# A four-layer metaformer block: order of the state update, and 3x3 weights taken by kernel column

### What does this kernel compute?

```python
xn = _ln_c(x)                              # layer norm over channels
x_top    = _conv(xn, w_top, b_top, 0)      # 1x1, 16 channels
x_center = _conv(xn, w_center, b_center, 0)
x_bottom = _conv(xn, w_bottom, b_bottom, 1)   # 3x3
sp_map = einsum('bnp,bpm->bnm', x_center, x_top)          # scores
sp_map = softmax(sp_map.reshape(bsz, -1), axis=1)         # over the whole map
sp_map = einsum('bnm,bmc->bnc', sp_map, x_bottom)         # mix
x = x + _conv(xn + sp_map, w_out, b_out, 1)               # 3x3
t = tokens(x)
t = t + _L0_ffn_ref(_ln_t(t), gate_w, experts)  # gates, 8 Sinkhorn steps, top-k, 8 experts
```

### Which lines change?

The load of the parameters and of the first 3x3 weights is divided: the first parameters (biases and 1x1 weights), kernel column 0 of `w_bottom`, its columns 1 and 2, the rest of the parameters. Both 3x3 weights are laid out by kernel column in DRAM. GpSimd splits them column by column: all of the first ones, then, once VectorE has the low parts of the first half, columns 0 and 1 of the output ones, column 2 after those of the second half, and the expert weights after the low parts of the first half's mix. TensorE waits for each column of weights by itself. The two dummy matmuls before the scores are gone; the scores stand inside the first convolution before its tap 3, the transposed maximum before tap 8, and its broadcast before tap 1 of the second half. VectorE alternates low parts and `b_center`; it makes all three shift weights after the state of images 0 and 1, where before it made one before the second mix and two before that state.

```diff
-            sp.dma_start(par[:], dram["params"]).then_inc(s["params_loaded"], 16)
-            sp.dma_start(w33[:, 0], dram["w_bottom"]).then_inc(s["wb_loaded"], 16)
+            sp.dma_start(par[:, 0:FIRST_PARAMS], dram["params"][:, 0:FIRST_PARAMS]).then_inc(s["first_params_loaded"], 16)
+            sp.dma_start(w33[:, 0, 0:COLUMN], dram["w_bottom"][:, 0:COLUMN]).then_inc(s["wb_loaded"], 16)
+            sp.dma_start(w33[:, 0, COLUMN:], dram["w_bottom"][:, COLUMN:]).then_inc(s["wb_rest_loaded"], 16)
+            sp.dma_start(par[:, FIRST_PARAMS:], dram["params"][:, FIRST_PARAMS:]).then_inc(s["params_loaded"], 16)
...
+            def split_column(which, dx, done):
+                cols = slice(dx * COLUMN, (dx + 1) * COLUMN)
+                split(w33h[:, which, cols], w33l[:, which, cols], w33[:, which, cols], done, 3 * which + dx + 1)
 
             pool.wait_ge(s["wb_loaded"], 16)
-            split(w33h[:, 0], w33l[:, 0], w33[:, 0], s["wb_split"], 1)
+            split_column(0, 0, s["wb_split"])
+            pool.wait_ge(s["wb_rest_loaded"], 16)
+            split_column(0, 1, s["wb_split"])
+            split_column(0, 2, s["wb_split"])
+            pool.wait_ge(s["wo_loaded"], 16)
+            pool.wait_ge(s["norm_lo"], 1)
+            split_column(1, 0, s["wo_split"])
+            split_column(1, 1, s["wo_split"])
             pool.wait_ge(s["norm_lo"], 2)
-            pool.wait_ge(s["wo_loaded"], 16)
-            split(w33h[:, 1], w33l[:, 1], w33[:, 1], s["wo_split"], 2)
+            split_column(1, 2, s["wo_split"])
             pool.wait_ge(s["we_loaded"], 16)
-            split(weh[:], wel[:], we[:], s["we_split"], 3)
+            pool.wait_ge(s["mix_lo"], 1)
+            split(weh[:], wel[:], we[:], s["we_split"], 7)
...
                         if dy == 0:
+                            pe.wait_ge(split_done, dx + 1)
...
-                        w = (3 * dy + dx) * C
+                        w = t * C
...
-            keep_clock(2, 5)
-            scores()
-            pe.wait_ge(s["wb_split"], 1)
-            conv33(0, xph, xpl, s["shift_hi"], s["shift_lo"], s["norm_hi"], s["norm_lo"], 0, s["bottom_done"],
-                   between={(0, 6): turn_max, (0, 7): spread_max,
+            conv33(0, xph, xpl, s["shift_hi"], s["shift_lo"], s["norm_hi"], s["norm_lo"], 0, s["bottom_done"], s["wb_split"],
+                   between={(0, 3): scores, (0, 8): turn_max, (1, 1): spread_max,
                             (1, 2): lambda: turn_bottom(0), (1, 3): lambda: sum_exp(0), (1, 4): lambda: mix(0)})
...
-            for dx in range(3):
-                shift_low(0, dx)
+            shift_low(0, 0)
+            center_half(0)
+            shift_low(0, 1)
+            center_half(1)
+            shift_low(0, 2)
...
             mix_half(0)
-            shift_weights(0)
+            dve.wait_ge(s["params_loaded"], 16)
...
             mix_half(1)
-            shift_weights(1)
-            shift_weights(2)
             dve.wait_ge(s["out_conv_done"], 1)
             dve.scalar_tensor_tensor(half(x, 0), bank(4), p("b_out"), half(x, 0), ALU.add, ALU.add).then_inc(s["x1_ready"], 1)
+            for j in range(3):
+                shift_weights(j)
             dve.wait_ge(s["out_conv_done"], 2)
```

More of the change, by code:

```diff
@@ L57 @@
 PARAM_COLS = sum(c for _, c in PARAM.values())
+FIRST_PARAMS = PARAM["gate_w"][0]
+COLUMN = 3 * C
 CONST = {}
@@ L82 @@
 SIGNALS = [
-    "x0_loaded", "x1_loaded", "params_loaded", "norm_consts_loaded", "consts_loaded", "wb_loaded", "wo_loaded", "we_loaded", "dft_loaded", "rows_stored", "scores0_in", "scores1_in", "scores2_in", "scores3_in",
+    "x0_loaded", "x1_loaded", "first_params_loaded", "wb_rest_loaded", "params_loaded", "norm_consts_loaded", "consts_loaded", "wb_loaded", "wo_loaded", "we_loaded", "dft_loaded", "rows_stored", "scores0_in", "scores1_in", "scores2_in", "scores3_in",
     "moe1_loaded", "moe2_loaded", "moe3_loaded", "stored",
@@ L451, in _ @@
             keep_clock(4, 5)
-            pe.wait_ge(s["params_loaded"], 16)
+            pe.wait_ge(s["first_params_loaded"], 16)
             for h in range(2):
@@ L458, in _, with conv33 @@
                     last.then_inc(s["proj_done"], 1)
-            def conv33(which, hi, lo, early_hi, early_lo, hi_done, lo_done, n0, done, halves=(0, 1), between={}):
+            def conv33(which, hi, lo, early_hi, early_lo, hi_done, lo_done, n0, done, split_done, halves=(0, 1), between={}):
                 for h in halves:
@@ L574, in early_gates @@
                 gate_tiles((4, 5))
-            pe.wait_ge(s["wo_split"], 1)
-            conv33(1, xph, xpl, s["mix_shift_hi"], s["mix_shift_lo"], s["mix_hi"], s["mix_lo"], 0, s["out_conv_done"], halves=(0,),
+            conv33(1, xph, xpl, s["mix_shift_hi"], s["mix_shift_lo"], s["mix_hi"], s["mix_lo"], 0, s["out_conv_done"], s["wo_split"], halves=(0,),
                    between={(0, 2): lambda: turn_bottom(1), (0, 3): lambda: sum_exp(1), (0, 4): lambda: mix(1)})
@@ L582, in _ @@
             pe.wait_ge(s["normed"], 3)
+            pe.wait_ge(s["params_loaded"], 16)
             gate_tiles(range(4))
@@ L1226, in _, with center_half @@
             norm(0)
-            dve.wait_ge(s["params_loaded"], 16)
-            for h in range(2):
+            dve.wait_ge(s["first_params_loaded"], 16)
+            def center_half(h):
                 dve.wait_ge(s["proj_done"], 2 * h + 2)
@@ L1825, in laid_out @@
         "params": np.concatenate([par[n] for n in PARAM], 1),
-        "w_bottom": a["L0_conv_w_bottom"].transpose(1, 2, 3, 0).reshape(C, 9 * C),
-        "w_out": a["L0_conv_w_out"].transpose(1, 2, 3, 0).reshape(C, 9 * C),
+        "w_bottom": a["L0_conv_w_bottom"].transpose(1, 3, 2, 0).reshape(C, 9 * C),
+        "w_out": a["L0_conv_w_out"].transpose(1, 3, 2, 0).reshape(C, 9 * C),
         "w_experts": a["L0_ffn_experts"].transpose(1, 0, 2).reshape(C, E * C),
```

### What does the profiler show before the change?

The page is one execution under the profiler, slowest core; times in us unless marked ns, Lnnn a source line. Parts: engine busy times, 40 slices in busy tenths (PEclk is TensorE's granted clock), DMA queues, the critical chain, the costliest instruction groups (busy, mean ns, idle before and its releaser), DMA issues.

```text
span 400.5 us, 5142 instructions
## 1 busy us (share of the span) xinstructions
PE 380.7 (95%) x1667; PEld 275.4 (69%) x1667; DVE 260.4 (65%) x570; ACT 290.2 (72%) x516; POOL 153.5 (38%) x126
## 2 busy tenths in 40 slices
PE   8999899989999999999999999999999999989895
PEld 2688666443647677777787767877777777656783
DVE  0846256884351866596764995767957497676776
ACT  4452245946112877987989889999999998887883
POOL 4270000740077629030477774121222356332235
PEclk9999899999999999999999999999999999999998
DMA  8950000000000042802011003034041001120332
GB/s 272 459 177 1 2 0 0 2 0 0 2 1 0 2 143 81 381 29 106 28 52 26 2 30 103 28 106 156 4 131 26 29 26 69 66 62 16 88 99 80
DMA packets 10731, 28.90 MB, mean 72 GB/s; under 512 B 1086, under 2 KB 2238, under 8 KB 10448
## 3 DMA queue, kind: packets, MB, share of 16 engines
q1 hardware_dynamic: 10704, 28.58, 20.8%
HBM read 27.95 MB, written 0.62 MB: 71 GB/s over the span
## 4 chain that ended last, share of the span: by engine, by line
PE 66%; DVE 16%; ACT 15%; issue 3%; POOL 0%; DVEq 0%; POOLq 0%
PE ps L421 16%; PE ps L422 15%; PE ps L423 15%; ACT hidh L1064 4%; ACT ps L1065 4%; PE ps L428 3%; DVE hidl L1426 2%; PE ps L722 2%; PE ps L433 2%; PE ps L661 1%; ACT rstd L951 1%; DVE bot L1343 1%; PE ps L444 1%; ACT rstd L953 1%; DVE small L1342 1%
## 5 line engine op out<-in xcount | busy, mean ns | idle before, releaser
L1426 DVE TENSOR_TENSOR hidl<-ps,hidh 128x512 fp32r<-128x512 f32 x160 | 108.3, 686 | 52.8 <-ACT ps L1065 51.0
L392 POOL TENSOR_TENSOR x<-x,parts 128x512 f32<-128x512 f32 x43 | 56.0, 1303 | 148.1 <-DVE parts L1436 96.9
L421 PE MATMUL ps<-xh,wh_all 128*128 128x512 f32 x160 | 74.3, 464 | 2.2 <-DVE hidl L1426 1.7
L1064 ACT ACTIVATE hidh<-ps,par 128x512 fp32r<-128x512 f32 x96 | 68.1, 710 | 8.5 <-PE ps L423 6.8
L421 PE MATMUL ps<-hidh,wh_all 128*128 128x512 f32 (+1 forms) x162 | 64.3, 397 | 4.4 <-DVE hidl L1426 4.2
L1065 ACT ACTIVATE ps<-ps,par 128x512 f32<-128x512 f32 x96 | 65.4, 682 | 0.0
L422 PE MATMUL ps<-xh,wl_all 128*128 128x512 f32 x160 | 63.4, 396 | 0.0
L422 PE MATMUL ps<-hidh,wl_all 128*128 128x512 f32 (+1 forms) x162 | 63.4, 391 | 0.0
L423 PE MATMUL ps<-hidl,wh_all 128*128 128x512 f32 (+1 forms) x162 | 63.1, 390 | 0.0
L423 PE MATMUL ps<-xl,wh_all 128*128 128x512 f32 x160 | 63.0, 394 | 0.0
L382 POOL TENSOR_TENSOR wl_all<-wa,wh_all 128x512 fp32r<-128x512 f32 x40 | 51.4, 1301 | 3.5
(11 more groups left out here) (252 smaller groups left out, 588.4 us busy)
## 6 DMA issues: line engine op xcount, KB each, us to landing
scores_all<-rows_scratch SPq DMA_DIRECT2D x48, 256.0 KB, 3.4
wa<-in_moe SPq DMA_DIRECT2D x2, 4096.0 KB, 15.8
wa<-in_moe SPq DMA_DIRECT2D x1, 2048.0 KB, 9.1
dft_x<-in_dft_x SPq DMA_DIRECT2D x1, 640.0 KB
dft_o<-in_dft_o SPq DMA_DIRECT2D x1, 640.0 KB
w<-in_w_bottom SPq DMA_DIRECT2D x1, 576.0 KB, 6.2
w<-in_w_out SPq DMA_DIRECT2D x1, 576.0 KB, 8.0
cst<-in_consts SPq DMA_DIRECT2D x1, 512.5 KB, 7.0
```

The lines of the kernel that those rows point to most:

```text
L392: pool.tensor_tensor(half(x, h), half(x, h), parts[:, n % 2, :], ALU.add).then_inc(s["state_added"], 1)
L421: pe.matmul(o, wh, xhi, start=start, stop=False)
L1064: act.activation(hidh[:, n % 2, f, :], sums, func, bias=bias).then_inc(s["hidden_hi_act"], 1)
L1426: dve.tensor_tensor(hidl[:, n % 2, f, :], bank(sums_bank(n, f)), f32(hidh[:, n % 2, f, :]), ALU.subtract).then_inc(s["hidden_lo"], 1)
```

### How long did it take before?

| what | value |
|---|---|
| median of 3 runs | 403.36 us (402.47 to 403.5) |
| profiled execution | 402.61 us, its span 400.5 us |
| TensorE (PE) busy | 380.7 us, 95% |
| VectorE (DVE) busy | 260.4 us, 65% |
| ScalarE (ACT) busy | 290.2 us, 72% |
| GpSimd (POOL) busy | 153.5 us, 38% |
| mean granted clock of TensorE | 0.992 |

### What was expected?

It took the first 56 us to be bound by TensorE and, between its stages, VectorE. From 403.36 us it subtracted 3.5 (gap 1.94 plus slow pace 1.6) and 0.8 (head), giving 399.1 us, range 397.6 to 401.2.

### What happened to the run time?

Faster: a run takes 1.1% less time than it did.

| | before | after |
|---|---|---|
| median, us | 403.43 (6 runs) | 398.86 (6 runs, 398.06 to 404.2) |
| ratio after / before | | 0.9893, 95% interval 0.9865 to 0.9922 |
| profiled execution, us | 402.61, its span 400.5 | 398.06, its span 395.9 |
| TensorE busy | 380.7 us | 378.3 us |
| mean granted clock | 0.992 | 0.999 |

The ratio is 4.3 us of 403.4, between 3.1 and 5.4. Some executions of every kernel have a lower mean clock and take 1 to 7 us longer, and the ratios leave out those more than 1.5% above the fastest of the same kernel (1 of 6 of the kernel after, none of the kernel before), so they are to be read rather than the medians.

The account below looks back on a forecast made before the run.

Parts of the forecast that it names:

- The path in the first 56 us: Up to 56 us the path runs through TensorE and, between its stages, VectorE; time gained there should reach the end.
- The gap before the centering: In the output convolution TensorE idles 1.94 us for the state of images 0 and 1; moving shift weights behind it saves that.
- The slow matmuls behind the gap: Centering and 14 of 15 matmuls after the idle time take 4.14 us, estimated 2.5 at the earlier pace; 1.6 us gained.
- The head: First convolution right behind the projections, scores moved inside: 0.65 us, perhaps 0.2 from the stop before the max broadcast; 0.8 counted.
- The shift weights fit behind the state: Three, about 1.1 us each, fit before image 2's convolution ends, or delay its state by tenths that its centering hides.
- GpSimd's later splits have slack: At the head, column 0 of the weights is split long before 12 us; GpSimd's later splits can wait; no size given.
- The way to no gain: Scores about 1.4 us later delay max, exponentials and mix; TensorE idles inside the first convolution, then runs slowly: 404.5 us; slower 0.05.

Follow-up runs that it names:

- one weight in the split: The kernel after, with one of the three shift weights put back behind the first mix, where GpSimd now splits the expert weights; 1.0006 of the kernel before, 403.22 us.

### Why was the prediction right?

It said 399.1 us, in a range of 397.6 to 401.2, with 0.88 for faster; measured were 398.86 us, 0.9893 of before, which is 4.3 us less (3.1 to 5.4). The main cause is the one it names: TensorE no longer waits 1.94 us in the output convolution for the state of images 0 and 1. That the sum came within 0.3 us is in part luck: one term was too large in the mean, and a gain that was not forecast made up for it. By its terms:

- **The path in the first 56 us runs through TensorE, and time gained there reaches the end.** Right. The first Sinkhorn matmul starts 3.92 us earlier (52.39, before 56.31), and the end 4.6 us.
- **The gap before the centering, 1.94 us.** Right, and the main cause of the gain. VectorE made two shift weights before the state of images 0 and 1, and TensorE idled for it. With the state ahead of them the centering follows the convolution with no idle time. With only this part of the change made, the kernel took 0.9931 of the time before, 2.8 us less (1.7 to 3.8), and the stretch from the end of the norm to the Sinkhorn steps went from 43.86 to 41.97 us, both at full pace.
- **The slow matmuls behind the gap, 1.6 us.** Right for the profile it was read from: the centering to the variance took 4.28 us there and takes 2.62 now, 1.66 less. As a term of the mean time it was too large: it let one profile's clock stand for every execution. A second profile of the same kernel before has the same gap (1.92 us) and a granted clock of 1.00 behind it, and is 1.55 us shorter in that stretch. With seven dummy matmuls in the gap and nothing else changed, the time fell by 0.8 us (0.04 to 1.6). Of 84 further executions of the kernel before, 27 had a mean granted clock of 0.999 or more over the whole kernel; their median is 402.07 us, and the one such execution of the kernel after took 398.06. So about 4.0 us of gain are there with next to no fall of the clock, though the second number is of one execution.
- **The head, 0.8 us: 0.65 from a first convolution right behind the projections, 0.2 from a stop at the broadcast of the maximum.** Right in direction, and by the profiles near in size. From the end of the norm to the first mix it takes 0.54 us less (24.10 - 11.32, before 24.22 - 10.90). The 0.2 is not there: from the matmul before the broadcast to the one behind it, it is 0.64 us in both kernels. With the head's part alone (and the expert weights split early, as before) the stretch was 0.5 us shorter, and the time 1.1 us (-0.2 to 2.4). With only the scores' old place restored in the kernel after, the stretch was 0.7 us longer. The first convolution does start right behind the projections when its low part is there. But GpSimd, which now splits column 2 of the weights when VectorE makes that low part, held it up in some executions, to 1.53 us from 0.76, and TensorE waited up to 0.54 us.
- **The shift weights fit behind the state.** Right. The state of image 2 ends at 43.21, some tenths later than it could, and its centering starts at 44.20.
- **"GpSimd's later splits have slack."** This was the blind spot, with no price in this kernel. The split results have slack for their readers, but the split itself shuts VectorE out when a VectorE instruction reads two operands in SBUF. The change puts the expert split at 30.2 to 33.7 us, where the kernel before made a shift weight. It costs nothing only because the shift weights have moved too. With one of them put back there, its two instructions took 3.54 us in place of 0.74, the second mix waited 2.46 us, the clock fell to 0.61, and the kernel took 1.0006 of the time before: the whole gain gone. The parts are not a sum to be taken in any order.
- **The way to no gain (scores late, a new stop inside the convolution).** It did not come. The maximum is spread about 2 us later than before (21.34, not 19.38), but the exponentials start at 21.54 us, as they did at 21.56, and TensorE has no wait from the first tap to the end of the output convolution.

So the terms add up thus: 1.9 us from the gap, some 0.8 in the mean for the executions in which the clock would have fallen, where 1.6 was forecast, and about 0.5 from the head in this stretch, where 0.8 was. The sum left out what arises behind the Sinkhorn steps: 0.7 us between the profiles before and after, 0.4 in the profile with the head's part alone. The two parts made alone give 2.8 and 1.1 us, 3.9 in sum, and both together 4.3. How often the clock falls behind that gap stays open, as does the cause of what arises behind the Sinkhorn steps.

### What carries over to other kernels?

Look at what an engine does between its last input and the result that another engine is idle for: work that nobody reads for long (these shift weights are first read at 191.8 us) belongs behind that result. Here moving some 2 us of it was worth 0.7% alone. Before adding the price of a clock fall to a gap, take a second profile: the gap is in each of them, the fall may not be. When a GpSimd stage is moved, lay it beside VectorE's timeline, not only beside its readers, and see which VectorE instructions with two SBUF operands it meets.

### What did the runs show of the hardware that was not expected?

- The same wait of TensorE may or may not bring a fall of the granted clock. After waits of 1.92 to 2.02 us in the output convolution it fell in one of three profiles; after two of 2.46 us it fell both times; after one of 0.84 and one of 1.37 us it didn't. Far behind the change, at 352 to 363 us, every one of the 14 profiles has a wait of 1.61 to 1.63 us; behind it the clock fell in five of them, to 0.50 at the lowest, and not in the other nine. The code there is the same in all. From the end of that wait to ScalarE's next `rstd` it took 5.4 us in the nine and 6.5 to 6.7 us in the five, so a fall cost 1.1 to 1.3 us there. From the profiles of the kernel after, without a fall, and of the kernel after with the expert split early, with one:

```profile
352.06 0.50 PE L435 MATMUL ps<-hidh,wh_all 128*128 128x512 f32 x1 [1.61 <-DVE hidl L1442]
```

```profile
351.93 0.50 PE L434 MATMUL ps<-hidh,wh_all 128*128 128x512 f32 x1 [1.63 <-DVE hidl L1441]
```

- The low stretch is at about half of the full pace (0.214 us from one 256-column matmul to the next, against 0.115), which is 1.2 GHz against 2.4.
- The exclusion of VectorE and GpSimd works both ways: in the kernel with one weight in the split, GpSimd's subtraction of column 2 began at 10.93, inside VectorE's low part of 10.79 to 11.55, and took 1.48 us in place of 1.00. The next low part, at 11.86, met the rest of it and took 1.17 us in place of 0.74.
